# Edge layer 2 with the skip part inside it and Wn1 ahead of its scatter-add, on one Trainium2 core

**Trace summary.** One profiled execution on the slowest core, in us unless ns is written; L12 is line 12 of the kernel. 1 busy time (PEld: TensorE's weight loads), 2 busy tenths in 40 slices (PEclk: granted clock), 3 DMA queues, 4 the chain that ended last, 5 costly groups with the idle time before them and its releaser, 6 DMA issues. The chain is left out here.

```text
span 3241.6 us, 36615 instructions
## 1 busy us (share of the span) xinstructions
PE 1292.9 (40%) x5867; PEld 1005.3 (31%) x5867; DVE 1434.2 (44%) x6645; ACT 888.2 (27%) x2208; POOL 2412.7 (74%) x2658
## 2 busy tenths in 40 slices
PE   5300222222222222222144545353645454554899
PEld 3200122222222222222123434242433343333777
DVE  9999412121212121212134444444444343436888
ACT  7677100000000000000012212122222222224999
POOL 2255688888888888888758888888888888865786
PEclk9755555555555555555555655556556555556999
DMA  2199544444444444444334444444444444445885
GB/s 78 34 395 387 165 83 80 83 80 83 80 83 82 82 82 81 83 81 83 39 70 66 72 65 72 66 71 67 71 67 68 69 70 68 68 111 155 275 284 190
DMA packets 270215, 347.69 MB, mean 107 GB/s; under 512 B 41332, under 2 KB 227672, under 8 KB 270168
## 3 DMA queue, kind: packets, MB, share of 16 engines
q0 software_dynamic: 137600, 104.17, 24.6%
q1 hardware_dynamic: 132568, 243.06, 23.5%
HBM read 191.72 MB, written 155.34 MB: 107 GB/s over the span
## 5 line engine op out<-in xcount | busy, mean ns | idle before, releaser
L683 POOL DMA_INDIRECT m_table<-sums,sums_at x391 | 629.7, 1610 | 151.5 <-issue 114.6
L683 POOL DMA_INDIRECT z_table<-sums,sums_at x391 | 633.3, 1620 | 141.2 <-issue 113.4
L833 ACT ACTIVATE sums<-pair_sums 128x256 f32<-128x256 f32 x392 | 149.7, 382 | 2052.9 <-PE pair_sums L899 1976.8
L895 PE MATMUL pair_sums<-got,same 128*128 128x128 f32 x392 | 154.6, 498 | 1151.1 <-DMA got<-g_table,gather_at 890.9
L657 POOL DMA_INDIRECT got<-z_table,gather_at x391 | 405.3, 1037 | 130.4 <-issue 110.6
L657 POOL DMA_INDIRECT got<-g_table,gather_at x391 | 389.0, 995 | 119.1 <-issue 119.1
L895 PEld LDWEIGHTS pair_sums<-got,same 128*128 128x128 f32 x392 | 98.3, 311 | 1207.2 <-issue 1127.0
L702 DVE COPY gather_at<-dst_i 128x10 int32 (+2 forms) x40 | 7.2, 183 | 900.1 <-DMA got<-g_table,gather_at 895.1
L895 PE MATMUL pair_sums<-message,same 128*128 128x128 f32 x392 | 120.3, 406 | 634.2 <-DVE message L758 634.2
L726 DVE SCALAR_TENSOR_TENSOR junk<-spread,key,before 128x128 bf16<-128x128 int32 (+2 forms) x782 | 321.2, 411 | 0.0
L895 PEld LDWEIGHTS pair_sums<-message,same 128*128 128x128 f32 x392 | 95.6, 300 | 642.9 <-issue 599.4
(11 more groups left out here) (155 smaller groups left out, 3367.2 us busy)
## 6 DMA issues: line engine op xcount, KB each, us to landing
z_table<-zt SPq DMA_DIRECT2D x39, 660.0 KB, 8.6
rows_n<-z_table SPq DMA_DIRECT2D x39, 660.0 KB, 8.3
rows_n<-in_x SPq DMA_DIRECT2D x39, 640.0 KB, 6.6
g_table<-gt SPq DMA_DIRECT2D x39, 640.0 KB, 7.2
spread<-in_src_by_tile SPq DMA_DIRECT2D x195, 128.0 KB
m_table<-zeros SPq DMA_DIRECT2D x195, 128.0 KB
spread<-in_dst_by_tile SPq DMA_DIRECT2D x195, 128.0 KB
mn<-m_table SPq DMA_DIRECT2D x39, 640.0 KB, 6.6
```

The costliest lines, as they stand in the source:

```text
L683: pool.indirect_dma_start(sums_table[:, :], bass.IndirectOffsetOnAxis(sums_at[0:n, b, j:j + 1], axis=0), sums[0:n, b, j, :], None, compute ...
L833: nc.scalar.activation(sums[0:n, b, pair[0]:pair[-1] + 1, 0:D], pair_sums[(b + k) % 2][0:n, 0:len(pair) * D].rearrange("p (j d) -> p j d", ...
L895: last = nc.tensor.matmul(bank_[0:n, 0:D], same_[:, 0:n], data[0], start=True, stop=(len(pair) == 1))
```

**Starting point.**

| quantity | value |
|---|---|
| time, median of 3 runs | 3232.43 us (3230.98 to 3233.04) |
| span of the profiled execution | 3241.6 us |
| POOL / DVE / ACT / PE busy over the span | 74% / 44% / 27% / 40% |
| edge layers 1 and 2 (400 to 2960 us), POOL's two kinds of DMA instruction | two thirds of the span and more |
| stretch 1620 to 2940 us (edge layer 2): POOL busy, DMA share, granted TensorE clock | 1031.85 us of 1320, 0.42, 0.56 |
| stretch 2960 to 3242 us (node stage 2): DMA share, rate, granted TensorE clock | 0.79, 257 GB/s, 0.98 |
| HBM read / written in all | 191.72 / 155.34 MB |

**Reference program.**

```python
h = relu(layernorm(x));  w = dis[src] * edge_weight * dis[dst]; w[src == dst] = 0      # dis = deg(src) ** -0.5
x1 = x + scatter_add(w * h[dst] -> src) + dis ** 2 * h                              # layer 1
h = relu(layernorm(x1))
filt = silu(edge_attr_50 @ We1 + be1) @ We2 + be2
agg = scatter_add(h[src] * filt -> dst)                                            # layer 2
out = x1 + h + silu(agg @ Wn1 + bn1) @ Wn2 + bn2
```

**Modification.**

1. Edge layer 2 also loads each node group's `z_table` rows (`zr`, 660 KB), takes their layernorm together with that of the gathered rows (20 columns of coefficients in place of 10), and forms the skip part `x1 + relu(layernorm(x1))` in `un`; the ReLU half stays in SBUF (`relu_z`). `un` goes to `g_table`, and for the last 16 full groups to a buffer `uo` in SBUF.
2. Wn1 is applied to the tile's sums before they are scattered. For that the pair's sums are formed transposed (one product of 256 columns, one of 128), copied to SBUF by ScalarE, multiplied by Wn1 into banks of their own (`weighed_p`), and copied out again.
3. The marks and the count of duplicates come from one VectorE instruction in place of two.
4. Node stage 2 starts with the 16 groups kept in SBUF. Per pair it turns the sums with TensorE, applies Silu straight from PSUM, multiplies by Wn2 and adds the result to `uo`, to which the bias was added by VectorE. It loads `m_table` for all groups and `g_table` for 23. GpSimd does nothing in it.

```diff
 # edge layer 2, SyncE, after a group's five spread loads
+                            if not isinstance(g, int) or g >= 2:
+                                sp.wait_ge(u_ready, g)
+                                keep_u(sp, g - 2, b)
+                            sp.dma_start(zr[0:n, b, 0:tiles, :], node_rows(z_table[0:N, :], g, tiles)
+                                         ).then_inc(rows_in[b], 16)
...
+                def keep_u(sp, g, b):
+                    if isinstance(g, int) and NG - DEEP <= g < NG:
+                        sp.dma_start(uo[:, g - (NG - DEEP), :, :], un[:, b, :, :]).then_inc(u_stored[b], 16)
+                    else:
+                        tiles, n = size(g)
+                        sp.dma_start(node_rows(g_table, g, tiles), un[0:n, b, 0:tiles, :]).then_inc(u_stored[b], 16)
 # edge layer 2, VectorE
-                                nc.vector.tensor_scalar(same[0:n, b, k, at:at + others], theirs, mine, None,
-                                                        ALU.is_equal)
+                                marks = same[0:n, b, k, at:at + others]
...
+                    def skip_part(g, i, b, tiles, n):
+                        dve.wait_ge(u_normed, g + 1)
+                        dve.wait_ge(u_stored[b], i * 16 + 16)
+                        for j in range(tiles):
+                            last = nc.vector.scalar_tensor_tensor(
+                                out=un[0:n, b, j, :], in0=zr[0:n, b, j, 0:D], scalar=r_now[0:n, b, j:j + 1],
+                                in1=un_p[j][0:n, :], op0=ALU.mult, op1=ALU.add)
+                        last.then_inc(u_ready, 1)
...
+                            if mlp and nxt and k == 0:
+                                node_stats(g + 1, i + b, 1 - b, nxt, nxt_n)
+                            if mlp and k == 1:
+                                skip_part(g, i, b, tiles, n)
                             if mlp and nxt and k == 2:
                                 norm(g + 1, i + b, 1 - b, nxt, nxt_n)
 # edge layer 2, ScalarE
                             act.wait_ge(summed, p + (PAIRS + 2))
+                            if mlp:
+                                act.wait_ge(weighed, p + 1)
+                                nc.scalar.activation(
+                                    turned_sums[:, (b + k) % 2, 0:len(pair) * n],
+                                    pair_sums[(b + k) % 2][:, 0:len(pair) * n], ACT.Copy).then_inc(turned_ready, 1)
+                                act.wait_ge(weighed, p + 3)
...
+                            if mlp and k == 4 and size(g + 1)[0]:
+                                node_norm(g + 1, 1 - b, *size(g + 1))
 # edge layer 2, TensorE
+                                if len(pair) == 2:
+                                    nc.tensor.matmul(bank_[:, 0:2 * P], data[1], same_[:, P:3 * P],
+                                                     start=True, stop=False, skip_group_check=True)
+                                nc.tensor.matmul(bank_[:, 0:n], data[0], same_[:, 0:n], start=(len(pair) == 1),
+                                                 stop=True, skip_group_check=True).then_inc(summed, 1)
                                 if to := pair_ahead(g, i, b, k, 1):
                                     make_filter(*to)
...
+                                for m in range(len(pair)):
+                                    last = nc.tensor.matmul(weighed_p[(b + k) % 2][0:n, m * D:(m + 1) * D],
+                                                            turned_sums[:, (b + k) % 2, m * n:(m + 1) * n], w1n[:, :],
+                                                            start=True, stop=True)
 # node stage 2, ScalarE and VectorE
-                    nc.scalar.activation(hidden[:, (b + k) % 2, 0:len(js) * n], hidden_p[(b + k) % 2][:, 0:len(js) * n],
+                    nc.scalar.activation(hidden[:, (b + k) % 2, 0:len(js) * n], mt_p[(b + k) % 2][:, 0:len(js) * n],
                                          ACT.Silu, bias=b1n[:, 0:1]).then_inc(hid_ready, 1)
...
+                    nc.vector.tensor_tensor(here, here, b2n[0:n, :].unsqueeze(1).to_broadcast([n, tiles, D]),
+                                            ALU.add).then_inc(biased, 1)
```

More of the change, by code:

```diff
@@ L36 @@
 PACE = {1: 3, 2: 1}
-ACT_TILES = 8
-AHEAD = {1: 4, 2: 6}
+AHEAD = {1: 4}
+DEEP = 16
 ZW = 132
@@ L44 @@
 assert NG * K == T and NG % 3 == 0 and NG % 2 == 1 and PAIRS > 2
-assert ACT_TILES == K - 2 and RING % 2 == 0 and NG % 2 == 1 and 2 < NG % RING < RING
-assert max(AHEAD.values()) <= RING - 2
+assert RING % 2 == 0 and NG % 2 == 1 and 2 < NG % RING < RING
+assert max(AHEAD.values()) <= RING - 2 and DEEP % RING == 0 and DEEP < NG
 class Steps:
@@ L337, in _ @@
                 pool.wait_ge(weights_in, 16 * 8)
[L338 to L347, removed]
+                pool_steps.link(nc.gpsimd.tensor_copy(rest[:, :], b2e[:, :]))
+                for quadrant in range(3):
+                    pool_steps.link(nc.gpsimd.tensor_copy(b2e_terms[:, 0:D], rest[:, :]))
+                    for at in range(quadrant + 1, 3):
+                        later = slice(at * Q, (at + 1) * Q)
+                        pool_steps.link(nc.gpsimd.tensor_copy(term[later, :], b2e_terms[later, 0:D]))
+                        pool_steps.link(nc.gpsimd.tensor_tensor(rest[later, :], rest[later, :], term[later, :],
+                                                                ALU.subtract))
+                pool_steps.link(nc.gpsimd.tensor_copy(b2e_terms[:, D:2 * D], b2e_terms[:, 0:D]))
                 for b in range(0, AHEAD[1], 2):
@@ L588, in pairs, with groups @@
                     return [range(j, min(j + 2, tiles)) for j in range(0, tiles, 2)]
-                def groups(eng, group, per_turn=None):
-                    with eng.Fori(0, NG // 2 - 1) as i:
+                def groups(eng, group, per_turn=None, first=0, last=NG // 2 - 1):
+                    for g in range(2 * first):
+                        group(g, g // 2, g % 2, K, P)
+                    with eng.Fori(first, last) as i:
                         if per_turn is not None:
@@ L597, in groups @@
                     if per_turn is not None:
-                        steps.leave(NG // 2 - 1)
-                    for g in range(NG - 3, NG + 1):
+                        steps.leave(last)
+                    for g in range(2 * last, NG + 1):
                         group(g, g // 2, g % 2, *size(g))
@@ L639, in group @@
                                 sp.dma_start(ea[:, b, held], attr_t[:, at]).then_inc(ea_in[b], 16)
-                    groups(sp, group)
                     if mlp:
-                        for b in range(RING):
-                            nodes_2.load(sp, b, 0, b, K, P)
+                        groups(sp, group, first=1, last=(NG - DEEP) // 2)
+                        for g in (NG - 1, NG):
+                            sp.wait_ge(u_ready, g + 2)
+                            keep_u(sp, g, g % 2)
+                        for b in range(2):
+                            sp.wait_ge(u_stored[b], 16 + 16 * len(range(b, NG + 1, 2)))
                     else:
+                        groups(sp, group)
                         sp.wait_ge(cleared, 16 * NG * PAIRS)
@@ L790, in _ @@
                     if mlp:
+                        node_stats(0, 0, 0, K, P)
                         norm(0, 0, 0, K, P)
                     groups(dve, group, 2 * (3 + (1 + ln_steps if mlp else 0)))
[L793 to L797, removed]
                 @block.scalar
@@ L803, in _ @@
                         act.sem_inc(hid_ready, 2)
+                        act.sem_inc(turned_ready, 2)
+                        for b in range(2):
+                            act.sem_inc(u_stored[b], 16)
                     else:
@@ L816, in norm, with node_norm @@
                         last.then_inc(normed_ready, 1)
+                    def node_norm(g, b, tiles, n):
+                        act.wait_ge(u_ready, g + 1)
+                        for j in range(tiles):
+                            at = tiles + j
+                            last = nc.scalar.activation(
+                                un_p[j][0:n, :], zr[0:n, b, j, 0:D], ACT.Relu,
+                                scale=coef[0:n, b, 0, at:at + 1], bias=coef[0:n, b, 1, at:at + 1])
+                        last.then_inc(u_normed, 1)
                     def hide(p, g, i, b, k, pair, n):
@@ L881, in group @@
                             p = g * PAIRS + k
+                            bank_, same_ = pair_sums[(b + k) % 2], same[0:n, b, k, :]
                             if mlp:
@@ L884, in group @@
                                     hide(*to)
+                                pe.wait_ge(message_ready, p + 3)
+                                data = [message[0:n, (b + k) % 2, m, :] for m in range(len(pair))]
+                                pe.wait_ge(compared, p + (PAIRS + 2))
+                                pe.wait_ge(turned_ready, p + 1)
+                                if len(pair) == 2:
```

(96 more changed lines are left out.)

168 lines of the change are left out of this document (51 added, 117 removed).

**Effect.** The edit saved 1.5% of the run time.

The changed kernel takes 3181.78 us (median of 4 runs, 3177.83 to 3188.53) against 3232.23 us (median of 4): 50.5 us less, a ratio of 0.9846 with a 95% interval of 0.9832 to 0.9860. The profiled executions span 3186.7 us and 3241.6 us.

| stretch | before, us | after, us | difference |
|---|---|---|---|
| start to the first scatter-add of layer 2 | 1676.5 | 1664.4 | -12.1 |
| first to the end of the last scatter-add of layer 2 | 1276.6 | 1319.0 | +42.4 |
| to the first load of node stage 2 | 7.3 | 7.4 | +0.1 |
| node stage 2, from that load's issue to the end | 281.2 | 196.0 | -85.2 |

A forecast was written before the change was run, and what follows sets the result against it. The prediction took POOL to pace edge layer 2 and transfers to be the floor of the changed node stage 2; 3232 - 65 - 6 + 27 = 3188 us, 8 times in 10 between 3150 and 3250.

The forecast's parts named there:

- The step that the moved work fits into VectorE's waits and costs nothing by itself: Edge layer 2: roughly 6 us VectorE, 6 us ScalarE, 4 us TensorE per group fit 13.4 us waits free.
- The step that the added transfers cost 0.7 us per group, 27 us in all, less 6 us for loads that go: Edge layer 2: two transfers per group delay POOL 0.7 us, 27 us in 39 groups; eight dropped loads return 6 us.
- The step that the stage's 66 MB need 204 us, so that it falls by 65 us: Node stage 2: 66 MB at 325 GB/s need 204 us, with its start some 217 us, so 65 us less.
- The step that ScalarE was the old stage's fullest engine and loses its normalising: Node stage 2: ScalarE the fullest engine; 141.0 us of normalising and another copy go, 96.4 us of Silu stays.

**Why the prediction was right, and where its terms were wrong.**

The forecast was 3188 us and the time is 3181.78 us. The direction and the two stages were right. That the total came out so close is luck: the gain in node stage 2 was 20 us larger than forecast and the loss in edge layer 2 21 us larger, and the two cancel.

**Main cause.** Node stage 2 fell from 281.2 to 196.0 us because the change lightens three engines at once that were each busy for 88% to 92% of it. Taking one load away from the old stage gave next to nothing: without ScalarE's normalising it took 278.4 us, without the z_table loads 277.2 us, without Wn1's product and copy 283.6 us. VectorE's load was not taken away by itself. Without the whole skip part, which lightens VectorE, ScalarE and GpSimd, it took 247.0 us, and then TensorE was busy without a gap. The other 51 us down to 196.0 us come only once Wn1's product (and with it the bias product) has left TensorE as well, and that alone had given nothing while VectorE was full. These 51 us are the difference of two runs; the last step was not run by itself.

**The step that the moved work fits into VectorE's waits and costs nothing by itself: right as far as the runs show.** VectorE waited 13.4 us per group for gathered rows before and waits 6.1 us after. Nor did GpSimd wait for the sums that the longer round of TensorE and ScalarE makes: worked out from the trace, from the fourth to the 37th group they were in SBUF at least 12.4 us before their scatter-adds began. The layer's pace is still that of GpSimd and the landings that it waits for.

**The step that the added transfers cost 0.7 us per group, 27 us in all, less 6 us for loads that go: too little.** Edge layer 2 grew by 42 us from its first scatter-add to its last, not by 21 us. The price had been taken from eight loads at the end of the layer and halved, because the transfers are issued just after a pair of scatter-adds. In the trace they mostly are: of 36 groups, 30 issued the load 0.9 to 1.6 us after a pair had been made. But they take some 7 us to land, the next pair is made 2 us after their issue and is in flight with them, and the pair behind it starts later. With the added transfers of 20 groups left out the kernel took 3161.66 us, 20 us less, and a group 32.89 us in place of 34.19 us: the transfers cost 1.0 us per group by the times and 1.30 us by the traces. Another 0.22 us per group over the 32.67 us of before stayed without them. Its cause is open; loads of keys that come in a bunch fit the trace, but were not tested. In the later groups, whose skip part is kept in SBUF, a group took 33.43 us, so the whole excess was 0.76 us there.

The Trainium skill, page "Perfetto Trace Analysis", section "DMA Instruction — SWDGE (GPSIMD)", says that a DMA instruction of GpSimd ends in the profile when the last of its descriptors is made, not when the data have been moved. The trace agrees: at the end of the layer, where no gathers stand between, the next pair of scatter-adds starts 2.5 to 2.7 us after the end of the last. That is why GpSimd's busy time per scatter-add stayed at 1614 ns while the layer grew.

**The step that the stage's 66 MB need 204 us, so that it falls by 65 us: mis-sized, and the wrong thing was the floor.** The stage fell by 85 us. Without 23 of its loads, 15 MB, it took 196.2 us, the same. The pace is the round of its engines, 0.95 us per pair, and it stayed the same near the end, where the DMA engines were busy for a share of 0.38. The ceiling of 325 GB/s came from dividing the old stage's 257 GB/s by its share of 0.79, and the new stage moved 401 GB/s for 120 us.

**The step that ScalarE was the old stage's fullest engine and loses its normalising: true, but no reason for the gain.** Without these 140 us of ScalarE alone the stage lost only 3 us.

**What to carry to other kernels.**

Where three engines are each about 90% busy, a change must lighten all of them; lightening one may show nothing (4 us at most here), and a part that looks worthless by itself can be worth some 50 us once the other is in. Work that an engine can take into its waits still brings its transfers along: ask what is in flight while they land, above all in front of an engine that waits for landings. Do not turn a rate and a busy share of one stage into a ceiling for another.

**What the runs showed of the hardware that was not expected.**

The DMA share does not stand for one rate. With a share of 1.01 the new node stage moved 401 GB/s; the old stage without its skip part, which loads rows from `z_table` instead, moved 329 GB/s at a share of 1.00; the new stage without its loads of the skip part moved 276 GB/s at 0.92. Why was not tested. The Trainium skill, page "DMA: Bandwidth & Descriptors", section "Where 436 GB/s comes from", gives about 358 GB/s, half of what a stack of HBM gives to two cores, as the limit of one core's transfers between HBM and SBUF, and 435 GB/s as that of the fabric. Here, with the kernel on one core, the 401 GB/s, loads from HBM and stores to it, lie above the first and below the second, so the measurement decides: 358 GB/s did not bind.

When a large transfer goes out decides which pair of scatter-adds waits behind it, and how long. This is worked out from the timelines of the changed kernel, of the changed kernel without 23 loads in node stage 2 (groups 1 to 36 of both), and of the one without the transfers of 20 groups (groups 20 to 36, which have theirs). Each time below runs from the end of making one pair to the start of making the next. Where the load of 660 KB left 0.8 us or more after the making of a group's pair 0 had ended (74 groups), pair 1 followed after 2.9 to 3.1 us, with one exception of 3.5 us, and pair 2 after 4.0 us in the mean and 5.3 us at most. Where it left earlier (15 groups), pair 1 followed only after 3.9 to 7.5 us, 5.5 us in the mean, and pair 2 after 2.9 to 3.0 us. The six longest times, 6.8 to 7.5 us, are all of groups whose load left before the making of pair 0 had ended. Without the transfers, in groups 3 to 19, pair 1 followed after 3.8 us at most, and in the kernel before after 2.96 to 3.11 us. That the moment of issue is the cause is argued from these numbers; no run moved it.
